# Attention block on eight cores: one visit of probabilities times values per head, ten probability tiles, later normalisation

## The edit

- `p_f` keeps six tiles, and four more tiles of probabilities live in rows 2 to 5 of `xy`, which holds x. After the last tile of head 9, x is loaded again into these rows (`x_back`). From step 80 on there are six tiles as before.
- The products of p and v come in one visit of eight tiles, at step 1 of the next head, for heads 0 to 9. Heads 10 and 11 keep visits of four.
- `normalise` of a head comes at step 7 of the next head instead of step 4, up to step 80.
- `w_raw` has two buffers.
- Projections of v and q/k are spread otherwise over the steps. In head 0 ScalarE takes the first exp ahead of reading the last chain of the prelude.
- In heads 9 and 10 `o_high` and `o_low` of pairs 2 and 3 come at other steps, and the low part of pair 2 on VectorE instead of GpSimd.

```diff
...
     PF = 6
+    RING = 10
     VISIT = 4
...
-    V_STEPS = {1: range(0, 3), 2: range(3, 5), 3: range(5, 6)}
-    V_STEPS_0 = {0: range(0, 2), 1: range(2, 4), 2: range(4, 5), 3: range(5, 6)}
-    QK0_STEPS = {3: range(0, 1), 4: range(1, 3), 5: range(3, 4), 6: range(4, 6)}
+    V_STEPS = {1: range(0, 2), 2: range(2, 4), 3: range(4, 6)}
+    V_STEPS_0 = {0: range(0, 2), 1: range(2, 4), 2: range(4, 6)}
+    QK0_STEPS = {4: range(0, 2), 5: range(2, 3), 6: range(3, 6)}
+    QK0_STEPS_0 = {3: range(0, 2), 4: range(2, 3), 5: range(3, 4), 6: range(4, 6)}
     QK1_STEPS = {7: range(0, 3), 8: range(3, 6)}
...
     turn = 2 * KT * LAST
-    O_HIGH = {turn - 1: 0, turn: 1, turn + 1: 2, turn + 3: 3, turn + 6: LAST - 1}
-    O_LOW_DVE = {turn + 1: 1, turn + 4: 3}
-    O_LOW_POOL = {turn - 1: 0, turn + 1: 2, turn + 7: LAST - 1}
+    O_HIGH = {turn - 1: (0,), turn: (1,), turn + 1: (2, 3), turn + 6: (LAST - 1,)}
+    O_LOW_DVE = {turn + 1: (1,), turn + 2: (2, 3)}
+    O_LOW_POOL = {turn - 1: (0,), turn + 7: (LAST - 1,)}
     held = (OUTS - 2, OUTS - 1)
...
         return k == part_pairs(c) - 1
+    place = {}
+    last_in, held_by = {}, {}
+    for s in range(TILES):
+        at = s % RING if s < turn else (s - turn) % PF
+        held_by[s] = last_in.get(at)
+        last_in[at] = s
+        place[s] = at
+    RELOADED = range(CT - (RING - PF), CT)
...
         xl = sb("xl", [P, CT, S], F32R)
-        w_raw = sb("w_raw", [P, UNIT])
+        w_raw = sb("w_raw", [P, 2, UNIT])
         wqk = [[sb(f"wqk{h}_{part}", [P, CT, P], F32R) for part in ("h", "l")] for h in range(2)]
...
+        x_back = {j: sem(f"x_back{j}") for j in RELOADED}
         x_in = {j: sem(f"x_in{j}") for j in range(CT) if j != GT - 1}
...
         biases_in = sem("biases_in")
-        w_raw_in = sem("w_raw_in")
+        w_raw_in = [sem(f"w_raw_in{i}") for i in range(2)]
         w_spare_in = [sem(f"w_spare_in{i}") for i in range(2)]
...
         def raw_of(u):
-            return spare[u][:, 0:UNIT] if u in spare else w_raw[:]
+            return spare[u][:, 0:UNIT] if u in spare else w_raw[:, through_raw.index(u) % 2, :]
...
+        def p_of(s):
+            return p_f[:, place[s], :] if place[s] < PF else xy[:, CT - RING + place[s], :]
         def y_of(j, i):
...
                 src = w_all[units[u][0]][units[u][1]]
-                sp.dma_start(raw_of(u)[:, BACK], src[:, BACK]).then_inc(w_spare_in[units[u][1]] if u in spare else w_raw_in, 16)
+                sp.dma_start(raw_of(u)[:, BACK], src[:, BACK]).then_inc(w_spare_in[units[u][1]] if u in spare else w_raw_in[0], 16)
...
                 else:
-                    sp.wait_ge(w_lo_done, lows_to(through_raw[through_raw.index(u) - 1]))
-                    if u == 2:
+                    k = through_raw.index(u)
+                    if k > 1:
+                        sp.wait_ge(w_lo_done, lows_to(through_raw[k - 2]))
+                    if k == 2:
                         sp.wait_ge(w_front_lo[0], 1)
-                    sp.dma_start(raw_of(u), src).then_inc(w_raw_in, 16)
+                    sp.dma_start(raw_of(u), src).then_inc(w_raw_in[k % 2], 16)
...
                     turn_max(hd + 1)
+                if s == turn + 2:
+                    sp.wait_ge(pv, turn)
+                    sp.wait_ge(p_sum, added(turn - 1))
+                    for j in RELOADED:
+                        sp.dma_start(xy[:, j, :], x_dram[j // GT, :, j % GT, :]).then_inc(x_back[j], 16)
                 if s in unit_at and unit_at[s] + 1 < len(units):
...
                     pool.wait_ge(p_sum, added(s) - 1)
-                nc.gpsimd.tensor_tensor(sums[:], p_f[:, (s - 1) % PF, :] if t == 1 else sums[:], p_f[:, s % PF, :],
+                nc.gpsimd.tensor_tensor(sums[:], p_of(s - 1) if t == 1 else sums[:], p_of(s),
                                         ALU.add).then_inc(p_sum, 1)
...
                     split_low(unit_at[s])
-                if s in O_LOW_POOL:
-                    o_low(O_LOW_POOL[s])
+                for k in O_LOW_POOL.get(s, ()):
+                    o_low(k)
...
                 else:
-                    act.wait_ge(w_raw_in, 16 * (through_raw.index(u) + 1))
+                    k = through_raw.index(u)
+                    act.wait_ge(w_raw_in[k % 2], 16 * (k // 2 + 1))
                 unit_free(act, u)
...
             read_qk(chains[4])
-            read_qk(chains[5])
...
-                    wait(act, pv, s - PF + 1)
-                    if s >= PF:
-                        act.wait_ge(p_sum, added(s - PF if (s - PF) % KT else s - PF + 1))
-                    nc.scalar.activation(p_f[:, s % PF, :], ps_s[:], ACT.Exp, scale=SCALE).then_inc(p_exp, 1)
+                    before = held_by[s]
+                    if before is not None:
+                        act.wait_ge(pv, before + 1)
+                        act.wait_ge(p_sum, added(before if before % KT else before + 1))
+                    nc.scalar.activation(p_of(s), ps_s[:], ACT.Exp, scale=SCALE).then_inc(p_exp, 1)
+                if s == 0:
+                    act.wait_ge(chain_done, number[chains[5]] + 1)
+                    read_rows(chains[5], slice(D, P), ka)
+                if s == 1:
+                    read_rows(chains[5], slice(0, D), qa)
+                    duplicate_q(chains[5])
                 if t == 1 and 1 <= hd < HEADS - 1:
...
                     duplicate_k(("qk", hd + 1, t - 3))
-                if s in O_HIGH:
-                    o_high(O_HIGH[s])
+                for k in O_HIGH.get(s, ()):
+                    o_high(k)
                 if s + 1 in unit_at:
...
                 j, i = divmod(c, NH)
+                if j in RELOADED:
+                    dve.wait_ge(x_back[j], 16)
                 dve.wait_ge(chain_done, first_out + c + 1)
...
                 maxes = (MAXES if hd + 2 < HEADS else MAXES_OUT).get(t, ()) if hd + 1 < HEADS else ()
-                if s in O_LOW_DVE:
-                    o_low(O_LOW_DVE[s])
+                for k in O_LOW_DVE.get(s, ()):
+                    o_low(k)
                 for c, k in out_steps.get(s - 1, ()):
...
                     copy_maxima(hd + 1)
-                if hd and t == 4:
+                if hd and t == (7 if s < turn else 4):
                     normalise(hd - 1)
...
                 for i in range(NH):
-                    last = nc.tensor.matmul(ps_o[i * D:(i + 1) * D, half_of(h)], v[:, n % 2, t, h, :], p_f[:, u % PF, half_of(i)],
+                    last = nc.tensor.matmul(ps_o[i * D:(i + 1) * D, half_of(h)], v[:, n % 2, t, h, :], p_of(u)[:, half_of(i)],
                                             start=(t == 0), stop=(t == KT - 1))
...
                     for s, by in ((o_lo_dve, O_LOW_DVE), (o_lo_pool, O_LOW_POOL)):
-                        order = [by[step] for step in sorted(by)]
+                        order = [pair for step in sorted(by) for pair in by[step]]
                         if k in order:
...
                 v_steps = (V_STEPS if hd else V_STEPS_0).get(t, range(0)) if n + 1 < PAIRS else range(0)
-                qk0_steps = QK0_STEPS.get(t, range(0)) if n + 1 < PAIRS else range(0)
+                qk0_steps = (QK0_STEPS if hd else QK0_STEPS_0).get(t, range(0)) if n + 1 < PAIRS else range(0)
                 out_items = list(out_steps.get(s, ()))
...
                         turn_part(hd)
-                    if s > LAG + 1:
-                        for u in range(s - LAG - VISIT + 1, s - LAG + 1):
+                    if hd:
+                        for u in range(s - KT - 1 if s < turn + KT else s - LAG - VISIT + 1, s - LAG + 1):
                             values(u)
...
                         next_max(hd + 1, m)
-                    for u in range(s - LAG - VISIT + 1, s - LAG + 1):
-                        values(u)
                     if n + 1 < PAIRS:
                         turn_v(("v", n + 1, hd % 2))
+                        run_qk0(qk0_steps)
+                    else:
+                        for u in range(s - LAG - VISIT + 1, s - LAG + 1):
+                            values(u)
                     for m in maxes[1:2]:
                         next_max(hd + 1, m)
-                    run_qk0(qk0_steps)
                     run_items(len(out_items))
...
                 if t == 6:
+                    run_qk0(qk0_steps[0:1])
                     run_items(1)
...
                         next_max(hd + 1, m)
-                    run_qk0(qk0_steps)
+                    run_qk0(qk0_steps[1:])
                     run_items(2 if maxes else len(out_items))
...
```

## What the kernel has to compute

```python
# x: (8, 768, 32, 32); 12 heads of 64; s = 1024
y = gn(x)                                   # 32 groups, eps 1e-5
xs = y.reshape(b, c, s).transpose(0, 2, 1)
q, k, v = split(xs @ in_proj_w.T + in_proj_b)
scores = q @ k.T / sqrt(64)                 # per head, 1024 x 1024
attn = softmax(scores)
out = (attn @ v) @ out_proj_w.T + out_proj_b
return x + out.transpose(0, 2, 1).reshape(b, c, h, w)
```

## Baseline

| | before |
|---|---|
| time, median of 3 runs | 458.35 us (457.98 to 459.37) |
| the profiled execution: its time | 459.53 us |
| its span, slowest core (core 7) | 457.7 us |
| spans of the eight cores | 453.5 to 457.7 us |
| granted TensorE clock, mean of a core | 0.990 (core 7) to 1.000 (core 4) |
| TensorE busy | 446.7 us, 98% of the span |
| VectorE, ScalarE, GpSimd busy | 255.3, 216.0, 259.0 us |
| chain of work that ended last | TensorE 94% |
| probabilities times values on TensorE (L882) | 384 matmul records, 87.7 us |

### One profiled run, no edit

One profiled execution on the slowest core, in us unless ns is written; L12 is line 12 of the kernel. 1 busy time (PEld: TensorE's weight loads), 2 busy tenths in 40 slices (PEclk: granted clock), 3 DMA queues, 4 the chain that ended last, 5 costly groups with the idle time before them and its releaser, 6 DMA issues.

```text
span 457.7 us, 5270 instructions; the slowest of 8 cores (453.5 to 457.7 us)
## 1 busy us (share of the span) xinstructions
PE 446.7 (98%) x1982; PEld 310.8 (68%) x1982; DVE 255.3 (56%) x396; ACT 216.0 (47%) x265; POOL 259.0 (57%) x123
## 2 busy tenths in 40 slices
PE   7999999999999999999999999999999999999995
PEld 6877768666766766676676668667766765866684
DVE  3579455556566555645665665556365667621345
ACT  1765655546436535444564364365455672433010
POOL 2523195574755665745847556657548686659400
PEclk9799999999999999999999999999999999999999
DMA  7421101100100210201012001101010101011017
GB/s 212 140 69 37 35 1 36 58 5 31 58 1 0 58 36 1 59 1 56 3 35 59 0 2 58 34 3 57 1 29 31 36 23 37 0 58 36 1 42 257
DMA packets 9770, 19.40 MB, mean 42 GB/s; under 512 B 2096, under 2 KB 3088, under 8 KB 9744
## 3 DMA queue, kind: packets, MB, share of 16 engines
q1 hardware_dynamic: 8736, 17.48, 12.6%
q10 hardware_dynamic: 1008, 1.57, 0.9%
HBM read 15.81 MB, written 3.19 MB: 42 GB/s over the span
## 4 chain that ended last, share of the span: by engine, by line
PE 94%; DMA 2%; DVE 1%; ACT 1%; issue 0%; SPq 0%; POOL 0%; DVEq 0%; ACTq 0%
PE ps_c L821 21%; PE ps_o L882 19%; PE ps_c L825 10%; PE ps_s L1015 10%; PE ps_s L1009 10%; PE ps_m L849 9%; PE ps_c L896 3%; PE ps_c L897 3%; PE ps_c L898 3%; DMA xy<-x_dram 2%; PE ps_c L870 1%; PE ps_o L821 1%; PE ps_s L919 1%; PE ps_m L864 1%; PE ps_o L825 1%
## 5 line engine op out<-in xcount | busy, mean ns | idle before, releaser
L425 POOL TENSOR_TENSOR sums<-sums,p_f 128x1024 f32<-128x1024 f32 x72 | 172.0, 2389 | 94.5 <-ACT p_f L577 93.9
L677 DVE TENSOR_REDUCE nmx_half<-ps_m 128x1 f32<-128x512 f32 x184 | 118.4, 685 | 105.7 <-PE ps_m L849 105.3
L577 ACT ACTIVATE p_f<-ps_s 128x1024 f32<-128x1024 f32 x96 | 98.4, 1025 | 143.1 <-PE ps_s L1015 142.8
L882 PE MATMUL ps_o<-p_f,v 128*64 128x512 f32 x384 | 87.7, 598 | 0.0
L1009 PE MATMUL ps_s<-qa,ka 128*128 128x512 f32 x192 | 60.0, 394 | 0.8 <-ACT p_f L577 0.8
L1015 PE MATMUL ps_s<-qb,kb 65*128 65x512 f32 x192 | 60.7, 397 | 0.0
L821 PE MATMUL ps_c<-xh,wqk_h 128*128 128x512 f32 x144 | 58.7, 407 | 0.6 <-ACT xh L479 0.6
L882 PEld LDWEIGHTS ps_o<-p_f,v 128*64 128x64 f32 x384 | 25.4, 136 | 49.6 <-issue 46.4
L849 PE MATMUL ps_m<-ka,qa 128*128 128x512 f32 x184 | 58.4, 398 | 0.0
L821 PE MATMUL ps_c<-xh,wqk_l 128*128 128x512 f32 x144 | 56.9, 395 | 0.0
L425 POOL TENSOR_TENSOR sums<-p_f 128x1024 f32<-128x1024 f32 x12 | 29.6, 2462 | 46.3 <-ACT p_f L577 46.3
(11 more groups left out here) (169 smaller groups left out, 534.4 us busy)
## 6 DMA issues: line engine op xcount, KB each, us to landing
w_raw<-w_qk_dram SPq DMA_DIRECT2D x11, 384.0 KB, 3.2
rcp<-inv_scratch SPq DMA_DIRECT2D x24, 128.0 KB, 3.0
xy<-x_dram SPq DMA_DIRECT2D x5, 512.0 KB, 9.1
w_raw<-w_out_dram SPq DMA_DIRECT2D x6, 384.0 KB, 3.1
w_raw<-w_v_dram SPq DMA_DIRECT2D x4, 384.0 KB, 3.7
out_dram<-xy SPq DMA_DIRECT2D x6, 256.0 KB, 2.4
out_dram<-xy ACTq DMA_DIRECT2D x5, 256.0 KB, 2.5
xy<-x_dram SPq DMA_DIRECT2D x2, 256.0 KB, 8.2
```

Source lines behind the costliest of these rows:

```text
L425: nc.gpsimd.tensor_tensor(sums[:], p_f[:, (s - 1) % PF, :] if t == 1 else sums[:], p_f[:, s % PF, :], ALU.add).then_inc(p_sum, 1)
L577: nc.scalar.activation(p_f[:, s % PF, :], ps_s[:], ACT.Exp, scale=SCALE).then_inc(p_exp, 1)
L677: nc.vector.tensor_reduce(nmx_half[:, m, i:i + 1], bank[:, half_of(i)], AX_X, ALU.max, negate=True).then_inc(max_done, 1)
L882: last = nc.tensor.matmul(ps_o[i * D:(i + 1) * D, half_of(h)], v[:, n % 2, t, h, :], p_f[:, u % PF, half_of(i)], start=(t == 0), stop=(t = ...
```

## Forecast, written ahead of the run

TensorE, busy 98% of the span, was taken as the bound. Visit entries (0.9 us), the first exp (0.97) and earlier low parts (0.7 to 0.8) sum to about 2.6 us: 458.35 less 2.6 is 455.7 us, range 454.3 to 457.4.

## Timing with the edit

Faster: a run takes 1.2% less time than it did.

| | before | after |
|---|---|---|
| time, median of 6 runs each | 458.86 us (457.73 to 459.72) | 453.26 us (from 452.65) |
| ratio, 95% interval | | 0.9883 (0.986 to 0.9905) |
| the profiled execution: its time | 459.53 us | 453.28 us |
| its span, slowest core | 457.7 us | 451.4 us |
| spans of the eight cores | 453.5 to 457.7 us | 448.9 to 451.4 us |

The change made the kernel 5.4 us faster by the ratio (458.86 times 0.0117; 4.4 to 6.4 by the interval). The forecast was 2.6 us and the range began at 454.3 us, so it was too timid.

What follows compares the result with a forecast made beforehand.

Steps and rivals of the forecast that it cites:

- TensorE bounds the kernel: Where the change acts, TensorE is busy 98% of the span; only shortening its stream or closing its gaps can count.
- Ten entries into a visit: Step 5 of heads 0 to 9: ten short visits go, their products stay; 0.09 us per entry, 0.9 us claimed.
- The first exp of head 0 ahead of the reading of the last projection chain: Step 1 of head 0: scores start 0.23 us after the matmul before, instead of 1.20; 0.97 us claimed.
- The earlier low parts of the third and fourth pair: Head 10: TensorE's 0.69 us wait for a low part goes, as it comes two steps earlier; 0.7 to 0.8 us.
- The later normalisation removes no wait: Moving normalisation later, like the second weight buffer, was claimed to remove no wait that TensorE has; no gain counted.
- The way to the slower side: Eleven heads: VectorE late behind the 7.3 us visit, 0.5 us each, 5.5 us in all, giving 461.2 us; slower: 0.08.
- The reload of x costs nothing: Head 10: reloading four tiles of x adds 2 MB while the DMA engines are nearly idle; no cost counted.

## Looking back

### Why the kernel became faster, and why by more than forecast

The main cause is the merging of the visits: for heads 0 to 9 the products of probabilities and values come in one visit of eight tiles instead of two of four, and each visit has a fixed price of 0.28 us on TensorE, which bounds the kernel. With the visits split again, and nothing else, the eight heads from 1 to 8 took 253.4 us, as before the change (253.45), instead of 251.2, and the stream to the last matmul was 2.81 us longer. The rest is two waits of TensorE that went, one for the first exp of head 0 (1.03 us) and one for a low part in head 10 (0.99 us), less a new one for maxima in head 0 (0.47 us). Together these are 4.4 of the 5.4 us measured; the last 1 us lies at the start and the end of the cores and stays open.

Point by point:

- *TensorE bounds the kernel, so only its own stream and its gaps count.* Right. The eight cores' TensorE streams, from the maxima of head 0 to the last matmul, shortened from 405.2 to 400.7 us, and the time followed.
- *Ten entries into a visit, 0.09 us each, give 0.9 us.* This is the step that failed: the term was mis-sized, 0.9 us forecast and 2.8 us measured. The count was right, and so was the idea that a visit has a price of its own. The price was taken only from the gap ahead of a visit. Another 0.14 us lies inside the group that the timeline merges, a third of it behind the first products and the rest behind the last: 16 records (four tiles) took 3.58 us, 32 (eight tiles) took 7.02, not 7.16. The transposes of v behind a visit took 0.42 us, without one 0.36. The forecast said that the products stay, and took for granted that their time did. The trace of before had it. Two timelines of the same visit on core 1, which starts at 190.31 and ends with the next start at 193.89, each opened at another moment inside it, show where its later records start:

```profile
190.79 3.17 PE L882 MATMUL ps_o<-p_f,v 128*64 128x512 f32 x14
```

```profile
193.36 0.60 PE L882 MATMUL ps_o<-p_f,v 128*64 128x512 f32 x2
```

  Twelve records lie between these two starts, in 2.57 us, 0.214 us each; sixteen at that pace are 3.43 us, and the visit took 3.58. The first two records took 0.48 us (190.31 to 190.79) and the last two 0.53 (193.36 to 193.89), where two at the pace take 0.43.
- The check on this price: with the long visit cut in its middle by three projection matmuls that stand there anyway, each of nine cuts cost 0.34 us, and behind head 0 TensorE waited for no other engine.
- The Trainium skill, page "TensorEngine Tiling (Array Packing)", section "Key Properties", says that changing the tiling mode drains TensorE. The visits are the 128 by 64 matmuls between 128 by 128 ones, and the trace agrees with a cost on both sides of them (0.09 us ahead, 0.10 us behind the last product). It doesn't prove the rule, since the visits also are plain float32 among float32r matmuls. Full-array float32 transposes start without a gap, 0.23 us behind the matmul ahead of them, which speaks against the type as the cause ahead of a visit. But the float32 transposes of the maxima, 128 by 8, start without a gap too (0.24 us), so a narrower shape alone doesn't bring the cost either. The first float32r matmul behind such transposes takes 0.31 us to the next start instead of 0.23, which speaks for the type as a part of the cost behind. The two were not separated by a run.
- *The first exp of head 0 ahead of the reading of the last projection chain gives 0.97 us.* Right by itself: with only this and the earlier low parts put into the old kernel, head 0 was 1.03 us shorter. In the changed kernel 0.47 us was given back, since the new spread of the projections leaves only three matmuls between the last two maxima of head 0, and VectorE takes 1.3 us for each. The same wait was there with the visits split again. The forecast did not look at what the new steps put next to each other.
- *The earlier low parts of the third and fourth pair give 0.7 to 0.8 us in head 10.* Right in kind, a little small: 0.99 us, and 0.83 of them went away when the old steps were put back in the changed kernel.
- *The later normalisation removes no wait.* True of the kernel before, and misleading about the change. With the long visit and the normalisation at its old step, the eight heads took 256.1 us, 4.9 more than the changed kernel, and the whole stream was 1.1 us longer than before the change. The visit at step 5 had hidden 1.41 us of VectorE between two groups of maxima. So the late normalisation earns nothing alone, yet it is what lets the long visit earn anything.
- *The way to the slower side: VectorE, with the moved normalisation bunched behind the long visit, is late once per head, 0.5 us each, 461 us.* It did not come. The visit took 7.0 us, not 7.3, and TensorE waited for no maxima behind it. A wait for VectorE once per head does appear, of near that size (0.61 us), with the normalisation left at step 4: there it stands at step 5, where the short visit is gone. So the late normalisation, which the forecast blamed, is the cure.
- *The reload of x costs nothing.* The stretch from the sums of head 9 to those of head 10, in which it runs, was 0.99 us shorter with it, and 0.99 us shorter in the old kernel with the first exp and the low parts moved, where nothing is reloaded. On core 1 the reload kept the DMA engines busy (share 0.99 from 370 to 375 us, 0.67 to 380), and TensorE did not wait in that time.

### What to carry to other kernels

Price a group of matmuls by two lengths of it, not by the gap ahead: what does not grow with the length is the price of the group, and it can hide inside the group's own time. When a long block leaves the bounding engine's step, ask which helper engine caught up under it; here 1.41 us of VectorE had to move with it, or the gain of 2.8 us would have turned into a loss. Compare kernels between marks in the bounding engine's stream: between marks, 0.3 us showed in one execution, while the whole times of the slowest core vary by over 1 us.

### What the runs showed of the hardware

The start differs from core to core by up to 3.3 us, more than any single part of the change is worth. In the profiled execution of before, the maxima of head 0 were turned at 44.0 us on one core and at 47.3 on another; in that of the changed kernel at 44.5 to 47.0. The late cores had a lower granted clock in the first 30 us: in before, the three cores at 1.00 came to this mark at 44.0 to 44.3 us, the five at 0.88 to 0.96 at 45.5 to 47.3. The first stretches of before on core 7, then on core 4 (stretch and its length, busy us of TensorE, its weight loads, VectorE, ScalarE and GpSimd with instructions, granted clock, share of the DMA engines, GB/s):

```profile
0.00:15.00 15.00, 10.85 (x68) 10.61 (x69) 6.08 (x14) 2.84 (x4) 3.65 (x10) 0.89 0.82 237
15.00:30.00 15.00, 14.36 (x65) 11.76 (x64) 9.71 (x18) 10.99 (x16) 7.31 (x5) 0.88 0.25 84
30.00:46.00 16.00, 16.00 (x72) 12.63 (x71) 13.98 (x22) 9.99 (x15) 5.50 (x3) 1.00 0.10 26
```

```profile
0.00:15.00 15.00, 12.62 (x79) 12.03 (x80) 7.34 (x16) 4.13 (x6) 4.79 (x11) 1.00 0.85 244
15.00:30.00 15.00, 14.36 (x66) 11.22 (x66) 11.07 (x18) 11.86 (x16) 6.63 (x5) 1.00 0.24 77
```

Core 7 ended at 457.7 us, core 4 at 453.5. A clock of 1.00 is the upper level, 2.4 GHz; the late core spent a part of the first two stretches at 1.2 GHz (TensorE was busy 10.85 us of 15 in the first), and was at the upper level from 30 us on. With the old steps of pairs 2 and 3, core 0 had 0.91 and 0.87 in the same stretches and ended at 452.8 us, while others of the same execution ended at 449.1. The clock is not all of it: another core of that execution, at 1.00 throughout, passed the mark at 45.1 us, over 1 us behind the earliest. The five changed kernels with the same code ahead of the mark had it at 44.2 to 45.1 us in the median of their cores, so this goes with the execution and the core, not with the kernel; the part of the measured 5.4 us that lies ahead of the maxima of head 0 and behind the last matmul, about 1 us, is of that size and was not traced further.
